# Constant products of TensorE at other places in an eight-layer graph network

## The edit

The digits become letters and capitals for the 32 quarters of the eight banks (the index in `QUARTERS`: V is the last quarter of bank 7, F that of bank 3, J that of bank 4, B that of bank 2, and 7 that of bank 1), and the places and counts of the constant products change. The order of all other work is the same on every engine. Turns of constant products (two products each) go from 187, 359, 72, 263 and 413 in the five strings to 134, 395, 80, 311 and 411; the whole kernel has 4582 constant products in place of 4316. The third string, used 13 times, is shown whole: its counts were 6, 2, 7, 5, 3, 5, 5 and 39 turns, and are 7, 4, 7, 7, 3, 8 and 44.

```diff
+QUARTERS = "0123456789ABCDEFGHIJKLMNOPQRSTUV"
...
 PE_TURNS = (
...
-    ("l777777lllla77llaeeee7777777aa77777laalllllllllalaeeallllelleeeleeeleeeeeeleeleelleeeaeeeeeaeelllleeleelleleee"
-     "eeleeeeeeleealeeelalaalleeeealeealelaallaelllleaelealelelell666llellll66666lllleeaee77777leallealalllaleealel"
-     "llallelleeleeelallaellellelllleellelleaaeeelllleallleeeeleeeeeellll777777777777777777777777777777777777777lll"),
+    ("lVVVVVVVllllaVVVVllVVVVVVVaeeeeVVVVVVVaalaalllllllllalaeeallllelleeeleeeleeeeeeleeleelleeeaeeeeeaeelllleeleell"
+     "eleeeeeleeeeeeeleealeeelalaalleeeealeealelaallaelllleaelealelelellllelllllllleeaeeleallealalllaleealFFFelllall"
+     "elleeleeelallaellellelllleellelleaaeeelllleallVVVVVVVVleeeeleeeeeellllVVVVVVVVVVVVVVVVVVVVVVVVVVVVVVVVVVVVVVVV"
+     "VVVVlll"),
...
-                    if turn.isdigit():
-                        keep_bank(int(turn))
+                    if turn in QUARTERS:
+                        keep_quarter(QUARTERS.index(turn))
...
-                def keep_bank(k):
+                def keep_quarter(q):
                     for _ in range(2):
-                        pe.matmul(banks[k][0:P, 0:P], ident_bf[:, :], ident_bf[:, :], start=True, stop=True)
-
-                lanes_run(PE_TURNS, ((g0,), (f0, g1, f1, g2), (f2, g3, f3)), prepare, keep_bank)
+                        pe.matmul(banks[q // 4][0:P, tile(q % 4)], ident_bf[:, :], ident_bf[:, :], start=True, stop=True)
+
+                lanes_run(PE_TURNS, ((g0,), (f0, g1, f1, g2), (f2, g3, f3)), prepare, keep_quarter)
```

More of the change, by code:

```diff
@@ L85 @@
 PE_TURNS = (
[L86 to L95, removed]
@@ L96 @@
-    ("l777777lllla77llaeeee7777777aa77777laalllllllllalaeeallllelleeeleeeleeeeeeleeleelleeeaeeeeeaeelllleeleelleleee"
-     "eeleeeeeeeleealeeelalaalleeeealeealelaallaelllleaelealelelell666llellll66666lllleeaee77777leallealalllaleealel"
-     "llallelleeleeelallaellellelllleellelleaaeeelllleallleeeeleeeeeellll777777777777777777777777777777777777777lll"),
[L99 to L108, removed]
+    ("pppppapapaaaaaappaaaaaaaaaaaVVVVVVVaVVVVVVVaaVVVVVVVVVVVVVVVVVVVVVaVVVVVVVaVVVVVVVaaaaVVVVVVVaaVVVVVVVaVVVVVVV"
+     "aaVVVVVVVVVVVVVVVVVVVVVaVVVVVVVVVVVVVVVVVVVVVVVVVVVVVVVVVVVeeeeVVVVVVVVe"),
@@ new lines @@
+    ("eVVVVVVVVVVVVVVVVVVVeaVVVVeeeeeeeaeeeeeeeeeeeaeeaeeeaeeaeeeeeaaeeeeeeaeeeeeeeVVVVVVVVVVVVVeeeeeaaVVVVVVVVVVVVV"
+     "VVVVVVVVVVVVeeeeaVVVeeVVeaVVVVVVVVVVVVVVVVVVaaaeaVVeVVVVVVVeVVVVVVVeVVVVVVVeeeeaaVVVVVVVaVVVVVVVaaVVVVVVVVVVVV"
+     "VVVVVVVVVaeeeeVVVVVVVeaeaaeeaeaVVVVVVVVVVVVVeVVVVVVVeeeeeaaVVVVVVVVVeVVVVVVVeVVVVVVVeeeVVVVVVVVVeVVVVVVVVeVVVV"
+     "VVVeeeeaVVVVVVVVVVVVVVVVVVVaeeeeaeeeeaeeVVVVVVVVVVVVVVVVVVVVVVVVVVVVVVVVVVVVVVVVVVVVVVVVVVVVVVVVllllVVVVVVVlll"
+     "lalleeeeaVVVVVVVVVVVVVVVVVVVVVVaelllVVVVVVlVVVlllllllaaaeaaVllealllelleeeeeleeeeeeelllleeeeeaeeeeelelalleeelle"
+     "eeleleeeaeeeleeeeeeaelleeeelaalaaleeeel777eleelaalllaellllVVVVeaelFFFealelleellllelllllllleeeealeallaalalllela"
+     "777777leelallelllleaeleeeelallJJJJellJllellleleellelleaaeeeellllalleeeelleeeeeellllVVVVVVVVVVVVVVVVVVVVVVVVVVV"
+     "VVVVVVVVVVVVVVVVVlll"),
@@ new lines @@
+    ("lVVVVVVVllllaVVVVllVVVVVVVaeeeeVVVVVVVaalaalllllllllalaeeallllelleeeleeeleeeeeeleeleelleeeaeeeeeaeelllleeleell"
+     "eleeeeeleeeeeeeleealeeelalaalleeeealeealelaallaelllleaelealelelellllelllllllleeaeeleallealalllaleealFFFelllall"
+     "elleeleeelallaellellelllleellelleaaeeelllleallVVVVVVVVleeeeleeeeeellllVVVVVVVVVVVVVVVVVVVVVVVVVVVVVVVVVVVVVVVV"
+     "VVVVlll"),
+    ("lVVVVVVVllllVVVVVVVlleeeeVVVVVVVVVVVVVVVVVVVVVeVVVVVVVVVVVVVlVVVVlleVVVVVVVVVlVVVVVVellllelllBBBBBBBBBBBBBBBBB"
+     "BBBBBBBBBBBBBeeVVVVVVVVVVVVVVVVllleelelllleeeeeeleeeeelleleeeeeeeeeeeelllleelleleleeeleeeeeelVVVVVeeVleeelFFFF"
+     "FFFFFFFFlJJJJJJJJJJJJJJJlleeeeBBBleeleFFFFlllBBBBBBBllellBBBBBBelBBBelFFFFFFFeFFFFFlleellellelllllllleeeeVVVVV"
+     "VVVVVleVVVVllBBBBBBBBBBlFFFFFFFFFFFFlellBBBBBBBeleleFFFFFFFlllBBBBBBllelleeleelellJJJJJJJJJJJJJllellelllleleel"
+     "leleVVVVVVVVeeeellllleleeelleeeeeellllVVVVVVVVVVVVVVVVVVVVVVVVVVVVVVVVVVVVVVVVVVVVVVllllVVVVVVVlll"),
@@ new lines @@
+    ("lVVVVVVVllVVVVVVVVVVVVVVVVVVVVVVVVVVVVVVVVVVVlllVVVVVVVVVVVVVlVVVlllllBBBBBBllBBBBBBBBBBBBBBBBBBBBBBBBBBBBBBBB"
+     "BBBBBBBBBBBBBBBBBBBBBBBBBlllllllVVlVVVVVVVVVVVVVVVVVVVVVVVVVVllllVVVVVVVVVVVVVVVVVVVVVVVVVVVVVVVVVVVVVVVVVVVVV"
+     "VVVVVVllllVVVVVVVllllVVVVVVVVVVVVVlVVVVVVVVVVVVVVVVVVVVVVVVlllllllllllllllllllFFFFFFFFFFFFFFFFFFFFFFllllJJJJJJ"
+     "llllJJJJJllllVVVVVVVVVVVVVlVVVVVVVVVVVVVVVVVVVVVVVVlllllllllllllllllllFFFFFFFFFFFFFFFFFFFFFFllllJJJJJJllllJJJJ"
+     "JllllVVVVVVVVVVVVVVVVVVVVVVVVVVVVVVVVVVVVVVVVVVllllVVVVVVVllVVVVVVVVllVVVVVVVllll"),
@@ L402, in lane_of, with lanes_run @@
                     yield from stage(g)
-        def lanes_run(turns, stages, prepare=None, keep_bank=None):
+        def lanes_run(turns, stages, prepare=None, keep_quarter=None):
             run = {lane: lane_of(stages[n]) for n, lane in enumerate("ael")}
```

## What the kernel has to compute

```python
x = x + gated_graph(norm(x), adj)        # g0: 3 steps of messages and a GRU cell
x = x + mixture_of_experts(norm(x))      # f0: 8 experts, the best 2 per node
x = x + graph_attention(norm(x), adj)    # g1
x = x + slice_attention(norm(x))         # f1: 8 heads, 64 slices
x = x + mean_graph(norm(x), adj)         # g2
x = x + state_space_block(norm(x))       # f2: convolution, chunked scan, 4 heads
x = x + graph_multihead(norm(x), adj)    # g3: 2 layers of 4 masked heads
x = x + capacity_ffn(norm(x))            # f3: the best 255 nodes of 512
```

## The kernel as it stood

| | |
|---|---|
| median of 3 executions | 3150.72 us (3149.2 to 3152.19) |
| span of the profiled execution | 3147.3 us |
| TensorE matmuls (PE) | 3047.3 us busy, 97% |
| weight loads (PEld) | 2126.0 us, 68% |
| VectorE (DVE) | 2202.2 us, 70% |
| ScalarE (ACT) | 1670.7 us, 53% |
| GpSimd (POOL) | 653.2 us, 21% |
| constant products (line 1088) | 4316 matmuls, 279.3 us |
| granted TensorE clock, 0 to 3000 us | 1.00 |
| chain that ended last | PE 68%, DVE 16%, ACT 11%, issue 3%, POOL 2% |

### Profiler output for the unedited kernel

One profiled execution on the slowest core, in us unless ns is written; L12 is line 12 of the kernel. 1 busy time (PEld: TensorE's weight loads), 2 busy tenths in 40 slices (PEclk: granted clock), 3 DMA queues, 4 the chain that ended last, 5 costly groups with the idle time before them and its releaser, 6 DMA issues.

```text
span 3147.3 us, 59446 instructions
## 1 busy us (share of the span) xinstructions
PE 3047.3 (97%) x23003; PEld 2126.0 (68%) x23034; DVE 2202.2 (70%) x7047; ACT 1670.7 (53%) x3346; POOL 653.2 (21%) x788
## 2 busy tenths in 40 slices
PE   8999999999999999999999999999999999999999
PEld 5676676666667676666767666676666766667776
DVE  3466767767677776767777677776777777676654
ACT  1335546554665646456464655645465465545534
POOL 0011303113131221213122130312313031121312
PEclk9999999999999999999999999999999999999999
DMA  3000000000000000000000000000000000000000
GB/s 127 18 8 15 1 24 1 25 1 5 21 1 24 1 11 14 1 24 1 24 1 11 15 1 24 1 25 1 4 21 1 24 1 8 1 5 5 2 8 5
DMA packets 28761, 40.48 MB, mean 13 GB/s; under 512 B 1344, under 2 KB 17728, under 8 KB 28224
## 3 DMA queue, kind: packets, MB, share of 16 engines
q1 hardware_dynamic: 28480, 36.67, 3.6%
HBM read 28.28 MB, written 4.19 MB: 10 GB/s over the span
## 4 chain that ended last, share of the span: by engine, by line
PE 68%; DVE 16%; ACT 11%; issue 3%; POOL 2%; another core or an unknown queue 0%; DVEq 0%
PE ps L455 55%; ACT scratch L1096 8%; PE ps L933 6%; DVE scratch L1922 3%; DVE scratch L1424 3%; PE ps L1088 2%; DVE scratch L1418 2%; DVE xn L1421 2%; PE ps L462 2%; DVE stats L1436 1%; ACT L1096 1%; POOL rstd L2131 1%; PE ps L599 1%; ACT adjf L1096 1%; DVE x_in_ln L1421 1%
## 5 line engine op out<-in xcount | busy, mean ns | idle before, releaser
L1096 ACT ACTIVATE scratch<-scratch 128x512 f32<-128x512 f32 (+4 forms) x832 | 569.3, 691 | 132.7 <-DVE scratch L1922 108.2
L455 PE MATMUL ps<-scratch 128*128 128x128 f32 (+6 forms) x4608 | 533.7, 378 | 10.2 <-DVE scratch L1814 5.4
L455 PEld LDWEIGHTS ps<-weights_sb,scratch 128*128 128x128 f32 (+3 forms) x3840 | 451.9, 182 | 131.6 <-issue 104.3
L2153 POOL TENSOR_SCALAR scratch<-scratch 128x512 f32<-128x512 f32 x512 | 362.1, 723 | 759.3 <-DVE scratch L1929 758.6
L455 PE MATMUL ps<-weights_sb,scratch 128*128 128x128 f32 (+3 forms) x3840 | 492.5, 276 | 3.2 <-DVE scratch L1576 2.8
L1096 ACT ACTIVATE scratch<-ps,weights_sb 128x512 f32<-128x512 f32 x368 | 253.2, 688 | 410.0 <-PE ps L455 409.8
L455 PE MATMUL ps<-xT,weights_sb 128*128 128x512 f32 x864 | 439.6, 603 | 2.6 <-DVE scratch L1814 0.4
L455 PEld LDWEIGHTS ps<-scratch 128*128 128x128 f32 (+5 forms) x4608 | 333.9, 159 | 146.6 <-issue 71.0
L1922 DVE CUSTOM_DVE_ANT_0 scratch<-ps,nomask 128x512 f32<-128x512 f32 x512 | 333.3, 682 | 24.7 <-PE ps L455 24.7
L933 PEld LDWEIGHTS ps<-weights_sb,scratch 128*128 128x128 f32 x2048 | 226.1, 141 | 173.8 <-issue 126.5
L2131 POOL TENSOR_TENSOR rstd<-ve,minus_half 128x4 f32<-128x4 f32 x112 | 125.0, 1117 | 936.1 <-DVE ve L1421 936.1
(11 more groups left out here) (174 smaller groups left out, 4613.1 us busy)
## 6 DMA issues: line engine op xcount, KB each, us to landing
adj<-adj SPq DMA_DIRECT2D x16, 1024.0 KB, 5.4
weights_sb<-weights SPq DMA_DIRECT2D x1, 4605.0 KB, 21.7
x_in<-x SPq DMA_DIRECT2D x16, 256.0 KB, 3.1
scratch<-scratch SPq DMA_DIRECT2D x32, 128.0 KB, 2.3
out<-x SPq DMA_DIRECT2D x16, 256.0 KB, 2.3
scratch<-raw SPq DMA_DIRECT2D x1, 1645.0 KB, 11.3
weights_sb<-weights SPq DMA_DIRECT2D x1, 499.0 KB, 5.5
scratch<-raw SPq DMA_DIRECT2D x1, 384.0 KB, 4.3
```

The lines of the kernel that those rows point to most:

```text
L455: return pe.matmul(o, lhsT, rhs, start=start, stop=stop, **k)
L1096: return act.activation(o, a, func, **k)
L2153: pool.tensor_scalar(p, p, cut(g, G3_RI + n, 1), 1.0, ALU.mult, ALU.mult).then_inc(s["att_p"], 1)
```

## Expected

It took TensorE to bound the kernel; third-string gains and costs nearly cancelled (1 to 2 us), and the start might free 2 to 5 us, giving about 3148 us, with 3133 to 3164 us holding it 8 times in 10.

## On the chip

About level: a run takes 0.14% more time than it did.

The changed kernel takes 3154.93 us (median of 20 executions, 3153.11 to 3155.87) against 3150.72 us before (20 executions, 3145.98 to 3153.12). The ratio is 1.0014, with a 95% interval of 1.0008 to 1.0021: 0.14% slower, a small but real loss of 4.2 us. The forecast of 3148 us lay on the other side; its range of 3133 to 3164 us holds the time, and the move stays within 0.2%.

What follows compares the result with a forecast made beforehand.

Steps and rivals of the forecast that it cites:

- Shorter fillings at the start: First string: 53 fewer turns of constant products may free 2 to 5 us, if the clock stays at 1.00.
- Removing three groups per graph step in the third string: Third string: dropping groups of 6, 10 and 10 products gives at most 1.55 us per graph, likely 0.7 us.
- Other groups of the third string grow: Third string: products added beyond the idle time delay TensorE, some 0.7 to 0.9 us per graph.
- Sixteen products: Third string, ahead of the transposes at 1137.98: sixteen more take 0.93 us against 0.36 us idle, 0.57 us late.
- the forecast for this part: Third string: additions and removals come close to nothing, 13 x 0.1 = 1 to 2 us.
- The first and last strings as an afterthought: Strings but the third: 53 fewer turns at the start, 36, 48 and minus 2 in the others; long waits.
- its own price of 0.058 us a product: Third string: one constant product takes 4.52 / 78 = 0.058 us.
- The strongest way to the other side: Third string: removed groups leave bare waits, additions beyond waits all count, 13 x 1.0 us, 3163 us; slower had chance 0.27.

## Looking back

### Why the forecast was wrong

**The main cause.** The change made the kernel 4.2 us slower (3154.93 against 3150.72 us) at its two ends. At the start it left TensorE without constant products through waits of 0.85 and 2.30 us. TensorE was busy 3.26 us of the 7.1 us from 40 us on, in place of 6.63, and then the granted clock fell to its lower level (1.2 GHz) for 6.8 us from about 47 us on; two groups of matmuls took 2.00 and 5.75 us in place of 1.13 and 3.70, which is 2.92 us. With 48 constant products put back in those two waits TensorE was busy 6.49 of the 7.1 us, the clock stayed at 1.00 and the kernel took 3151.7 us. At the end, groups of constant products grew past the waits that they fill, above all one of 32 that became 60 and takes 3.35 us where 1.92 us were free; with the last two strings of turns as before the kernel took 3152.61 us. With both mended it took 3149.39 us (the kernel before, in the same session, 3150.63 us).

The page "TensorE: Matmul & The Clock Gate" of the Trainium skill says in Part 1 that "the default state is throttled, and activity releases the throttle"; the clock's fall when TensorE had been busy 3.26 us of 7.1, and its staying when that was 6.49 us, agree with it. The same page of the Trainium skill, under "Terms", prices a throttled stretch at about its length times the share of the clock that is missing, which gives an estimate of 6.8 x 0.5 = 3.4 us. The trace shows 2.92 us, and it decides: TensorE stood still for 0.78 us of the 6.8 us anyway, and (6.8 - 0.78) x 0.5 = 3.0 us.

**Shorter fillings at the start "may free 2 to 5 us, if the clock stays at 1.00".** This step failed, and it is the largest part of the loss. The dropped early products did free something: eight matmuls near 30 us began at 28.8 to 29.2 us in the four profiles with the shortened first string, against 31.6 and 31.9 us in the two with that of before. But they took 5.78 to 6.61 us there, against 3.65 and 5.04 us, since the clock had not risen yet. By 35 us those four kernels lay between 0.41 us ahead of the kernel before and 0.23 us behind it; the other profile with the first string of before, where the clock rose later, lay 1.70 us behind. What is left of the gain is thus anything from nothing to 2.1 us. And then the condition didn't hold. The forecast had named it and given it neither a price nor a chance, though the stretch of 40 to 50 us of the kernel before shows what hung on it: four groups of constant products are 0.83 + 2.17 + 0.83 + 0.94 = 4.8 us of the 9.51 us that TensorE is busy there, and what stands right behind is matmul work of 4.8 us that takes longer at half the clock. What the clock does when a product without a reader goes is the first question and not a proviso.

**Removing three groups per graph step in the third string, 1.55 us on the chain of waits, gives 0.7 us.** It gave nothing: waits of 0.44, 0.50 and 0.66 us came in their place, 1.60 us. That a constant product stands on the chain of waits doesn't mean that it delays what follows. The chain goes back through the instruction ahead on the same engine whenever no wait is left to see, and a filler of the right size leaves none.

**Other groups of the third string grow, which adds 0.7 to 0.9 us per graph step.** All changes of this string together cost under 0.05 us per step. The free time was read too small. Sixteen products, 0.93 us in all, were set against the 0.36 us ahead of the first transpose, but the group of four transposes shrank from 1.10 to 0.68 us as well, as each had waited for its own tile. What a group takes beyond the shortest one of its kind (1.10 against 0.60 us for four transposes) can be waiting too. The two errors, gain too large and cost too large, cancelled: the forecast for this part, 1 to 2 us in all, was near the measured 0.2 to 0.5 us by luck. The kernel before with the third string alone changed took 3151.2 us against 3150.63 us, no difference that can be measured.

**The first and last strings as an afterthought.** The forecast gave the last two graph steps no cost ("long waits"), though by its own price of 0.058 us a product the 96 more of the fourth string are 5.6 us of TensorE's time; the second string's 72 more had no term either, and the delay grew by 0.30 us there. The last two steps cost 2.4 to 2.6 us of the 5.5 us in the profile: 1.15 us at the group of 60, 0.3 to 0.4 us between 3000 and 3080 us, and 0.94 us near the end, where sixteen products were added at the same place as in the third string. In the third string the waits of another lane's transposes took them up; in the last step no such lane is left, and the next matmuls simply start 0.89 us later.

**The strongest way to the other side** was said to be bare waits plus additions that all count, 13 x 1.0 us, 3163 us. Bare waits did come back; the additions did not all count, and the true slowdown came from stretches that this rival didn't mention.

### What to carry to other kernels

A filler, a matmul that nobody reads, is judged by what the clock does without it, at the sparse ends of the kernel first: list the stretches in which the filler is a large part of what TensorE does and take its absence there at half rate. Where the engine stays busy without it, expect a removed filler to come back as a wait of the same length, and a longer one to be free up to all the waiting behind it, that inside groups included. Strings that are used once can outweigh one that is used 13 times, and a pattern that fits the steady state must be sized anew where a lane has run dry.

### What the runs showed of the hardware

- At the clock's lower level the eight matmuls of 512 columns took 5.75 us in place of 3.70, a factor of 1.55 and not 2, because the clock came back before they ended; the two ahead of them, 2.00 in place of 1.13, show 1.77.
- The clock at the very start differs between executions of the same code. The first 300 us are the same code in the kernel before and in the one with the third string alone, and the eight matmuls with the mask at 31 us took 3.65 us in one and 5.04 us in the other, which put the latter 1.70 us behind by 35 us. In the profile of the kernel with the two waits at the start filled, the clock's late rise shows directly, in its 10 us stretches from 20 us on:

```profile
20.00:30.00 10.00, 10.00 (x30) 5.85 (x30) 0.00 (x0) 1.28 (x2) 0.00 (x0) 0.50 0.66 260
30.00:40.00 10.00, 9.22 (x24) 3.97 (x22) 1.92 (x7) 0.69 (x1) 0.00 (x0) 0.76 0.00 0
```

- In the profile of the changed kernel the stretch of 20 to 30 us reads 1.00, though the two matmuls at 25.17 us take 2.07 us, as at the lower level. A 1.00 ahead of the first change of the clock can't be trusted here; durations can. By the trace's record of the clock its rise to the full level came at 30.49 us in the kernel before, at 34.68 us in the one with the third string alone changed, and at 33.41 to 34.75 us in the four with the shortened first string.
- Such differences of 1.7 us are a part of the spread of the kernel before, 3145.98 to 3153.12 us, and of the 1.4 us by which its profile flatters it. The two kernels with the first string of before spread over 6.5 to 7.3 us, the four with the shortened one over 1.3 to 2.8 us (the changed kernel 3153.11 to 3155.87). Why stays open, and so does whether the constant products that it dropped ahead of 30 us move the moment at which the clock rises: four profiles with its early code and two with that of before don't tell that apart, and no run was made for it.
